# A Perceiver block on one core: one pool of PSUM banks, a later output projection, V evicted in one piece

**Trace summary.** How to read it: one execution, slowest core, us unless ns; L and a number is a source line. 1 busy time by engine, 2 the same in 40 slices (tenths; PEclk the granted TensorE clock), 3 DMA queues, 4 the chain that set the end, 5 groups by cost and what they waited for, 6 DMA issues and landing times.

```text
span 1190.7 us, 21987 instructions
## 1 busy us (share of the span) xinstructions
PE 1033.6 (87%) x6940; PEld 879.4 (74%) x6940; DVE 738.5 (62%) x1400; ACT 491.0 (41%) x1073; POOL 443.7 (37%) x571
## 2 busy tenths in 40 slices
PE   0898888987889989789889888988878999999996
PEld 0887767866777877578778777777756888888885
DVE  3677676767777676654646456554555766566654
ACT  2665455544655555442333223333236322222221
POOL 1354444444444443211101101010012866776672
PEclk9999999999999999897899999888877999999999
DMA  5522234212333334204323323222222111111101
GB/s 163 160 78 64 72 94 120 72 58 87 106 90 101 88 96 128 73 25 159 94 77 111 89 75 104 69 74 72 74 69 109 41 54 37 45 54 54 45 27 48
DMA packets 83324, 96.86 MB, mean 81 GB/s; under 512 B 25121, under 2 KB 43122, under 8 KB 82930
## 3 DMA queue, kind: packets, MB, share of 16 engines
q1 hardware_dynamic: 82576, 95.03, 26.3%
q10 hardware_dynamic: 578, 0.13, 0.1%
q0 software_dynamic: 32, 0.02, 0.0%
HBM read 80.39 MB, written 12.66 MB: 78 GB/s over the span
## 4 chain that ended last, share of the span: by engine, by line
PE 71%; DVE 10%; issue 9%; ACT 5%; POOL 1%; DMA 1%; ACTq 1%; DVEq 1%; SPq 0%; POOLq 0%
PE bank L241 55%; PE bank L216 9%; PE bank L237 5%; DVE f L230 3%; ACT f L227 2%; DVE f L504 1%; PE bank L212 1%; PE bank L526 1%; ACT f L903 1%; DVEq L74 1%; ACT f L900 1%; ACTq L74 1%; ACT f L409 1%; DMA f<-in_L_attn_WO_dram 1%; DVE f L467 1%
## 5 line engine op out<-in xcount | busy, mean ns | idle before, releaser
L241 PE MATMUL bank<-f,f 128*128 128x512 f32 (+3 forms) x4776 | 812.9, 331 | 63.3 <-DVE f L230 22.9
L241 PEld LDWEIGHTS bank<-f,f 128*128 128x128 f32 (+1 forms) x4776 | 639.9, 185 | 173.3 <-issue 54.1
L230 DVE TENSOR_TENSOR f<-bank,f 128x512 fp32r<-128x512 f32 x308 | 206.1, 686 | 188.6 <-ACT f L227 186.5
L216 PE MATMUL bank<-f,f 128*128 128x128 f32 x1152 | 172.8, 280 | 65.5 <-DVE f L616 28.9
L227 ACT ACTIVATE f<-bank 128x512 fp32r<-128x512 f32 x308 | 177.4, 593 | 95.2 <-PE bank L216 88.5
L216 PEld LDWEIGHTS bank<-f,f 128*128 128x128 f32 x1152 | 134.6, 143 | 92.9 <-issue 33.5
L937 POOL TENSOR_TENSOR f<-f,f 128x512 f32<-128x512 f32 x32 | 33.4, 1043 | 270.5 <-DVE f L934 270.5
L1155 ACT ACTIVATE f<-bank 128x512 f32<-128x512 f32 x64 | 38.4, 599 | 178.7 <-PE bank L241 178.7
L1178 POOL TENSOR_TENSOR f<-f,f 128x512 f32<-128x512 f32 x62 | 79.8, 1288 | 65.3 <-DVE f L1174 65.3
L465 POOL TENSOR_TENSOR f<-f,f 128x512 f32<-128x512 f32 x32 | 42.0, 1314 | 159.5 <-ACTq L74 106.2
L237 PE MATMUL bank<-f,f 128*128 128x256 f32 x546 | 78.6, 292 | 11.0 <-DVE f L230 6.1
(11 more groups left out here) (88 smaller groups left out, 878.8 us busy)
## 6 DMA issues: line engine op xcount, KB each, us to landing
f<-in_ctx_dram SPq DMA_DIRECT2D x83, 256.0 KB, 2.9
f<-x_scratch SPq DMA_DIRECT2D x64, 256.0 KB, 3.0
f<-in_x_dram SPq DMA_DIRECT2D x32, 256.0 KB, 3.2
x_scratch<-f SPq DMA_DIRECT2D x32, 256.0 KB, 2.0
f<-in_L_ffn_W_fc_dram SPq DMA_DIRECT2D x32, 256.0 KB, 2.7
f<-in_L_ffn_W_proj_dram SPq DMA_DIRECT2D x32, 256.0 KB, 3.3
f<-in_ktab_dram SPq DMA_DIRECT2D x83, 64.0 KB, 1.9
out_dram<-f SPq DMA_DIRECT2D x16, 256.0 KB, 2.0
```

What stands on the lines that cost most here:

```text
L216: f = lambda e, i=i, a=a: e.transpose(dst[:, i, :], a, ident[0:rows, 0:rows])
L230: return maybe("dve", lambda e: e.tensor_tensor(lo, src, hi.bitcast(F32), ALU.subtract), sem(name + "_lo"), waits, when)
L241: f = lambda e, i=i, a=a, b=b: e.matmul(dst, a, b, start=(first and i == 0), stop=(last and i == n - 1), skip_group_check=check)
```

**Starting point.**

| | before |
|---|---|
| time, median of 3 runs | 1193.63 us |
| time of the profiled execution | 1192.47 us |
| span of the profile | 1190.7 us |
| PE busy, whole span | 1033.6 us (87%) |
| DVE / ACT / POOL busy | 738.5 / 491.0 / 443.7 us |
| PE busy in 550 to 850 us | 262.9 of 300 us |
| PE busy in 850 to 900 us | 35.7 of 50 us |
| PE busy in 950 to 1150 us | 200.0 of 200 us |
| chain of waits: PE / DVE / issue / ACT | 71% / 10% / 9% / 5% |
| DMA packets under 512 bytes | 25121 of 83324 |

**Computes.**

```python
x = x + xattn(_layernorm(x), ctx_1024, mask, rms_scale, q_w, kv_w, out_w)   # 4 heads, 1 KV head, 1601 keys, masked
x = x + attn(_layernorm(x), WQ, WK, WV, WO)                                 # 16 heads of 32, causal over 64 tokens
x = x + ffn(_layernorm(x), W_fc, ln_w, ln_b, W_proj)                        # weights quantized to -1, 0, 1

# attn
Q, K, V = (heads(WQ), heads(WK), heads(WV))          # x @ W, split in 16 heads
score = einsum('bhqd,bhkd->bhqk', Q, K) / sqrt(32) + causal_mask
score = exp(score - max(score)); score = score / sum(score)
return einsum('bhqk,bhkd->bhqd', score, V) @ WO

# ffn
h = gelu(einsum('btd,hd->bth', x, absmean(W_fc)), approximate=False)
return einsum('bth,dh->btd', layernorm(h, ln_w, ln_b), absmean(W_proj))
```

**Patch.** It does three things. All banks come out of one list from self attention on: `take()` gives the one that was returned first, `give()` puts a bank at the end of the list, at the place in the program where its last reader is laid out. The output projection moves in its slot from 3.55 to 4.45, which is behind weight sums (3.9), probabilities times V (4) and Q/K products (4.1). V is evicted whole by one ScalarE instruction into a larger `Vt`, and four transfers instead of two lay it out in `Vb`; they move all of V instead of half of it, in pieces of 128 bytes as before.

```diff
-    bank_m, bank_s, bank_p, bank_e = ring((0, 1)), ring((2, 3)), ring((5, 4)), ring((6, 7))
+    gfree, pool = {}, []
+    def take():
+        return pool.pop(0)
+    def give(k, freed):
+        gfree[k] = freed
+        pool.append(k)
...
     def s2_start():
         for k in range(4):
-            gfree[k] = tok["early"]
+            give(k, tok["early"])
...
     def s2_late():
-        gfree[5], gfree[6], gfree[7] = done["lgout"], done["pt", 2 * nb - 1], done["enc", nb - 1]
-        gfree[4] = misc[0]
+        give(5, done["lgout"])
+        give(6, done["pt", 2 * nb - 1])
+        give(7, done["enc", nb - 1])
+        give(4, misc[0])
...
     def s2_v(i):
-        k = bank_m()
+        k = take()
...
-        for h, x in ((0, 0), (64, 1)):
-            f = lambda e, h=h, x=x: e.activation(own[h:h + 64, :, :, x, x, :], src[h:h + 64, :, :, x, :], ACT.Copy)
-            t1 = op("act", f, sem("a_V"), [tk, tok["v0"], *d2("pv", i - 2)])
-        for h, x in ((0, 1), (64, 0)):
-            f = lambda e, h=h, x=x: e.activation(Vt[h:h + 64, w, :, :, :], src[h:h + 64, :, :, x, :], ACT.Copy)
-            t2 = op("act", f, sem("a_V"), [tk, *tok["lg"], *d2("vx", i - 2)])
-        gfree[k] = [t2]
-        for h, x in ((0, 1), (64, 0)):
-            tx = dma(own[64 - h:128 - h, :, :, x, 1 - x, :], Vt[h:h + 64, w, :, :, :], f"a_vx{w}",
-                     [t2, tok["v0"], *d2("pv", i - 2)])
-        tok["vx", i] = [tx]
-        tok["v", i] = [t1, tx]
+        src = Vt[:, w, :, :, :].rearrange("p b c (x f) -> p b c x f", x=2)
+        tv = op("act", lambda e: e.activation(Vt[:, w, :, :, :], bank[k][:, :].rearrange(
+            "p (c b g) -> p b c g", c=4, b=2), ACT.Copy), sem("a_V"),
+                [tk, *tok["lg"], *d2("vx", i - 2)])
+        give(k, [tv])
+        for h in (0, 64):
+            for x in range(2):
+                tx = dma(own[64 * x:64 * x + 64, :, :, x, h // 64, :], src[h:h + 64, :, :, x, :], f"a_vx{w}",
+                         [tv, tok["v0"], *d2("pv", i - 2)])
+        tok["vx", i] = tok["v", i] = [tx]
...
-        at(s + 8, 3.55, lambda i=i: s2_O(i))
+        at(s + 8, 4.45, lambda i=i: s2_O(i))
```

More of the change, by code:

```diff
@@ L574, in stage_O @@
         last = i == ni - 1
-        k = bank_m() if last else NM
+        k = take() if last else NM
         tk = products(bank[k][:, :], terms, "s_o",
@@ L583, in stage_O @@
         if last:
-            gfree[k] = [to]
+            give(k, [to])
         else:
@@ L740, in few @@
     sP = late(2, 8, 64)
-    Vt, caush = late(2, 2, 4, 32), late(64)
+    Vt = late(2, 2, 4, 64)
+    late.at = CONST + EARLY + LATE - 1024
+    caush = late(64)
     late.at = CONST + EARLY + 8192
@@ L852, in ln_T @@
         tok["xnT", i] = [tt]
-        gfree[k] = split("n_XT", dst, dsth, dstl, [tt, *free])
-        tok["XT", i] = gfree[k]
+        tok["XT", i] = split("n_XT", dst, dsth, dstl, [tt, *free])
+        give(k, tok["XT", i])
     def store(i, dst_d, k, tk):
@@ L867, in s2_T @@
         ln_T(i, XT[0][:, u % 2, :, v * 128:(v + 1) * 128],
-             XT[1][:, u % 2, :, v * 128:(v + 1) * 128], bank_m(),
+             XT[1][:, u % 2, :, v * 128:(v + 1) * 128], take(),
              [*tok["early"], *d2("proj", u - 2)])
     def s2_qk(u, which, c):
-        k = bank_m()
+        k = take()
         w = 1 - which
@@ L881, in s2_qk @@
         o = (QT, KT)[which][:, u % 2, c, :]
-        gfree[k] = [op("act", lambda e: e.activation(o, bank[k][:, 0:256], ACT.Copy), sem("a_QK"),
-                       [tk, *tW[w], *tok["early"], *d2("sc", 2 * u - 3)])]
-        tok["qk", u] = gfree[k]
+        tok["qk", u] = [op("act", lambda e: e.activation(o, bank[k][:, 0:256], ACT.Copy), sem("a_QK"),
+                           [tk, *tW[w], *tok["early"], *d2("sc", 2 * u - 3)])]
+        give(k, tok["qk", u])
     def s2_v(i):
         u, v = i // 2, i % 2
-        k = bank_m()
+        k = take()
         terms = []
@@ L895, in s2_v @@
         tok["proj", u] = [tk]
-        src = bank[k][:, :].rearrange("p (c b x f) -> p b c x f", c=4, b=2, x=2)
         w = i % 2
         own = Vb[:, w, :, :, :].rearrange("p b c (x s f) -> p b c x s f", x=2, s=2)
-        for h, x in ((0, 0), (64, 1)):
-            f = lambda e, h=h, x=x: e.activation(own[h:h + 64, :, :, x, x, :], src[h:h + 64, :, :, x, :], ACT.Copy)
-            t1 = op("act", f, sem("a_V"), [tk, tok["v0"], *d2("pv", i - 2)])
-        for h, x in ((0, 1), (64, 0)):
-            f = lambda e, h=h, x=x: e.activation(Vt[h:h + 64, w, :, :, :], src[h:h + 64, :, :, x, :], ACT.Copy)
-            t2 = op("act", f, sem("a_V"), [tk, *tok["lg"], *d2("vx", i - 2)])
-        gfree[k] = [t2]
-        for h, x in ((0, 1), (64, 0)):
-            tx = dma(own[64 - h:128 - h, :, :, x, 1 - x, :], Vt[h:h + 64, w, :, :, :], f"a_vx{w}",
-                     [t2, tok["v0"], *d2("pv", i - 2)])
-        tok["vx", i] = [tx]
-        tok["v", i] = [t1, tx]
+        src = Vt[:, w, :, :, :].rearrange("p b c (x f) -> p b c x f", x=2)
[8 more added lines that the diff above has]
+        tok["vx", i] = tok["v", i] = [tx]
     def s2_scores(i, r):
@@ L915, in s2_scores @@
         if x == 0:
-            tok["ks", i, b] = bank_s()
+            tok["ks", i, b] = take()
         k = tok["ks", i, b]
@@ L932, in s2_scores @@
                 sem("a_msk"), [tk, tok["caus"], *tok["lg"], *d2("ptT", i - 1, b), *d2("den", i - 1, b)])
-        gfree[k] = [tm]
+        give(k, [tm])
         tn = op("dve", lambda e: e.tensor_reduce(nm2[:, b, :], sP[:, b, :, :], AX.X, ALU.max, negate=True),
@@ L944, in s2_PT @@
     def s2_PT(i, b):
-        k = bank_p()
+        k = take()
         tt = transposes(bank[k][:, :].rearrange("p (c k) -> p c k", c=4),
@@ L949, in s2_PT @@
         tok["ptT", i, b] = [tt]
-        gfree[k] = [op("act", lambda e: e.activation(PT2[:, b, :], bank[k][:, :], ACT.Copy),
-                       sem("a_PT"), [tt, *tok["late"], *d2("pvr", i - 1, b)])]
-        tok["pt", i, b] = gfree[k]
+        tok["pt", i, b] = [op("act", lambda e: e.activation(PT2[:, b, :], bank[k][:, :], ACT.Copy),
+                              sem("a_PT"), [tt, *tok["late"], *d2("pvr", i - 1, b)])]
+        give(k, tok["pt", i, b])
         td = op("dve", lambda e: e.tensor_reduce(dn2[:, b, :], sP[:, b, :, :], AX.X, ALU.add), sem("a_rc"),
@@ L959, in s2_PV @@
     def s2_PV(i, b):
-        k = bank_e()
+        k = take()
         for c in range(4):
@@ L976, in s2_PV @@
         tok["en", i] = tok["enr", i, b] = [t]
-        gfree[k] = [t]
+        give(k, [t])
     def s2_ET(i):
-        k = bank_m()
+        k = take()
         dst = bank[k][:, :].rearrange("p (c r) -> p c r", c=4)
@@ L984, in s2_ET @@
         tok["enT", i] = [tt]
-        gfree[k] = split("a_ET", dst, ET2[0][:, :, :], ET2[1][:, :, :], [tt, *tok["late"], *d2("o2", i - 1)])
-        tok["ET", i] = gfree[k]
+        tok["ET", i] = split("a_ET", dst, ET2[0][:, :, :], ET2[1][:, :, :], [tt, *tok["late"], *d2("o2", i - 1)])
+        give(k, tok["ET", i])
     def s2_O(i):
-        k = bank_m()
+        k = take()
         terms = []
@@ L1022, in w_gamma @@
                                                  ALU.mult, ALU.add), sem("f_gm"), [tg])
-        gfree[k] = [tg]
+        give(k, [tg])
         tok["gam"] = [op("dve", lambda e: e.tensor_scalar(gam[:, 2:4], gam[:, 0:2], -1.0, None, ALU.mult),
@@ L1058, in w_T @@
             o = WPb[:, (t % 4) * 4:(t % 4) * 4 + 4, (t // 4) * 128:(t // 4) * 128 + 128]
-        gfree[k] = [op("act", lambda e: e.activation(o, dst, ACT.Copy), sem("f_W"),
-                       [tt, *tok["late"]])]
-        tok["wb", m] = gfree[k]
+        tok["wb", m] = [op("act", lambda e: e.activation(o, dst, ACT.Copy), sem("f_W"),
+                           [tt, *tok["late"]])]
+        give(k, tok["wb", m])
     for i in range(ni):
@@ L1121, in few @@
     XF = [late(2, 4, 128, dt=F32R), late(2, 4, 128, dt=F32R)]
-    bank_h, bank_t, bank_o = ring((2, 3)), ring((5, 4)), ring((6, 7))
     def s3_WF(n):
@@ L1151, in s3_h @@
             terms += [(XF[0][:, u, c, :], w), (XF[1][:, u, c, :], w)]
-        k = bank_h()
+        k = take()
         tk = products(bank[k][:, :], terms, "f_h", [tok["WF", n], *tok["XT", ni + i], *gfree[k]])
         g = gg[i % 3][:, n * 512:(n + 1) * 512]
-        gfree[k] = [op("act", lambda e: e.activation(g, bank[k][:, :], ACT.Gelu),
-                       sem("f_gelu"), [tk, *tok["sc_end"], *d2("gT", i - 3)])]
-        tok["gelu", i, n] = gfree[k]
+        tok["gelu", i, n] = [op("act", lambda e: e.activation(g, bank[k][:, :], ACT.Gelu),
+                                sem("f_gelu"), [tk, *tok["sc_end"], *d2("gT", i - 3)])]
+        give(k, tok["gelu", i, n])
         tok["h", i] = [tk]
@@ L1183, in s3_T @@
     def s3_T(i, n):
-        k = bank_t()
+        k = take()
         tt = transposes(bank[k][:, :].rearrange("p (c r) -> p c r", c=4),
@@ L1188, in s3_T @@
         prev = d2("p", i, n - 2) if n > 1 else d2("p", i - 1, n + 2)
```

(9 more changed lines are left out.)

**Predicted.** TensorE was taken to set the pace in self attention. Waits of 25 us, first tiles 2 and clock 4 make 31 us, less 1 for colliding transfers: 1163 us predicted, range 1146 to 1182 us.

**Effect.** New time over old: 0.9544, so faster.

| | before | after |
|---|---|---|
| time, median of 4 runs each | 1190.66 us | 1137.62 us (1134.23 to 1141.79) |
| ratio of the times | | 0.9544, 95% interval 0.9498 to 0.9589 |
| time of the profiled execution | 1192.47 us | 1141.79 us |
| span of the profile | 1190.7 us | 1140.0 us |
| start of the first eviction of transposed probabilities | 555.5 us | 558.2 us |

The kernel became faster by 53 us. The two lowest rows cut the traces at the same work: from the first eviction of transposed probabilities (L950 before, L946 after) to the first gelu (L1155, L1150). This stretch took 349.1 us before and 297.9 us after, which is 51.2 us less; what lies ahead of it took 2.7 us more and the rest 2.2 us less, which gives the 50.7 us between the two spans.

What follows compares the result with a forecast made beforehand.

Steps and rivals of the forecast that it cites:

- the clock term: Self attention: fewer TensorE gaps give back some clock; 30 us at most, of which 4 us were counted.
- the two terms of waits: Self attention: 10.4 us of transpose waits for V's eviction plus 15 us of split waits go, 25 us on the path.
- The bank term: Self attention: the pool gives the transpose of the attention output another bank, taking away 10.4 us of waits for V's eviction.
- The projection term: Self attention: the later projection puts other products behind the split in 12 of 16 tiles; 15 of 21.8 us of waits go.
- The rival on transfers: Self attention: V's small transfers delay layernorm loads, VectorE makes masks and splits late, 1.5 us a tile; 1208 us, slower 0.03.
- Two small terms: First tiles before 560 us add about 2 us; in the feed-forward part, with TensorE fully busy, the pool brings nothing.

**Why the prediction missed its range.**

The kernel takes 1137.62 us after the change instead of 1190.66; 1163 us was predicted, with 1146 us as the lowest. The direction was right; the gain was 53 us instead of about 31. (The forecast's own terms, 25, 2 and 4 us less 1, are 30 us, which from 1193.63 us is 1163.6.)

**Main cause.** From the first eviction of transposed probabilities to the first gelu the trace shrank from 349.1 to 297.9 us, which is practically the whole difference between the two traces. 31.9 us of this are idle time of TensorE that went (50.6 to 18.8 us). The other 19.3 us are busy time (298.5 to 279.2 us) for the same products: behind the gaps the granted clock had stood at its lower level, 1.2 GHz, in part of the tiles. With only the gaps of the kernel before filled with products that are thrown away, and its banks, evictions and dependences kept, the kernel went from 1192.99 to 1174.86 us (8 to 26 us by the interval), this stretch's clock from 0.87 to 0.94, and the program's own 351 products of 128x512 from 109.1 to 93.1 us; so about 18 us of the time hang on the clock behind these gaps. Of the three parts, two carry the gain: with the four rings of banks alone put back the kernel took 1156.32 us, with the projection alone put back at its old place 1152.6 us.

**The step that failed: the clock term.** The prediction read a clock of 0.86 from 750 to 800 us, put the whole loss at 30 us at most, and counted 4 of them, with no reason given for so small a share. In the trace of the kernel before, the windows of one tile had 1.00 up to 827 us, TensorE busy for 1.43 of 3.80 us, then 0.50 for 6 us, and 0.98 after. The fall came behind the gaps which the change was to remove, and it went with them: the clock was 0.92 from 575 to 850 us before and 0.99 from 580 to 815 us after, and 19.3 us of busy time went where 4 were counted. What low clock is left stands mostly at the two ends of the stretch: 0.52 up to 575 us and 0.72 from 850 us on before, 0.59 up to 580 us and 0.75 from 815 us on after. Windows of 3 us, or the time of one and the same row of products (8.15 us for the projection and the 20 products behind it in one tile, 5.37 us in another, behind the same waits), would have pointed to this before. The clock term alone does not carry the forecast out of its range: with 15 us more for it, it would be 1148 us; the two terms of waits below were short by 6.5 us together. The Trainium skill, in "TensorE: Matmul & The Clock Gate", section "A second HAM failure mode: psum-queue depth-cycling", tells of frequent short idle times between groups of matmuls that make the clock swing between its two levels. This trace agrees, with 0.50 and 1.00 as the two levels within 10 us; going round the banks is not by itself what did it here, since filling the gaps, with the four rings kept, was enough.

**The bank term was right, and a little small.** 10.4 us were predicted, the waits of a transpose for V's last eviction (L903). They went entirely. Not counted were 3.7 us of transposes and weight work that waited for Q/K evictions (L882) in the same ring, and these went too. With the four rings alone put back the kernel took 1156.32 us, 18.7 us more, though not by waits for V: transposes waited again for the V eviction (3.2 us, less than before since it is one instruction) and for Q/K evictions (6.1 us); TensorE's idle time was 8.9 us and its busy time 6.8 us more than with the pool. Behind two gaps of 2.32 us the same 36 products took 4.76 and 5.68 us, against 3.20 us where no gap was.

**The projection term was right in kind.** 15 of 21.8 us of waits for the two halves of a split were predicted to go. In the stretch 17.8 of 23.7 us went. With the projection alone put back at its old place the kernel took 1152.6 us, with 13.2 us more idle time.

**V evicted whole is the smallest part.** The four short evictions of 0.38 us each became one of 0.59 us (8.3 us for 14). With the four pieces and two transfers alone put back the kernel took 1142.86 us; its ratio to the kernel before, 0.9586 (0.9518 to 0.9653), is not apart from that of the whole change, 0.9544 (0.9498 to 0.9589). The late projection has Q/K products in front of it, which hide most of the later split: TensorE's idle time rose by 3.2 us only.

**The rival on transfers did not come.** It said that V's doubled small transfers would delay the loads for layernorm, with VectorE standing behind them. Packets under 512 bytes rose from 25121 to 42017 and VectorE's waits for these loads in the stretch from 4.4 to 7.6 us. V's own transfers still landed in a median of 2.1 us, and TensorE has no wait for a transfer among its rows; VectorE was busy for 195.8 of 297.9 us and had room to catch up. The price put on this rival, 1208 us, does not follow from its own terms either: 1.5 us in each of 16 tiles are 24 us, which is 1218 us.

**Two small terms.** 2 us were to come from the first tiles ahead of this stretch, and it began 2.7 us later instead; the kernel before with filled gaps, unchanged up to there, began it 2.1 us later than before too, so this is most likely spread between executions. The feed-forward part brought nothing, as predicted: TensorE is busy for 50.00 of 50 us there at clock 1.00, before and after.

**The parts do not add up one by one.** Undone singly they cost 15.0, 18.7 and 5.2 us, 38.9 us in all, against 53 us for all three. What fits is that most of the clock's part comes back only with longer gaps: with the projection alone put back, gaps of 0.94 to 1.46 us stood ahead of it and TensorE's busy time did not rise at all (275.2 against 279.2 us). This is argued and not shown: which part alone would have ended the loss was not run.

**What to carry to other kernels.**

When TensorE sets the pace, price a gap by what runs behind it too: compare the same group of products behind gaps in several tiles, and look at the granted clock in windows of a few us around it, not in an average over 50 us. If the low clock sits right behind the gaps, expect it to go with them. Products that are thrown away, put in the gaps, separate the clock from the wait in one run. Expect the clock to differ between executions of one kernel: in seven runs the kernel before took 1182 us at a mean granted clock of 0.963 and 1191.68 to 1199.02 us at 0.949 to 0.953.

**What the runs showed of the hardware.**

Short gaps were enough for the lower clock level. In the kernel before, two of 1.53 and 0.85 us, with 1.2 us of small products between, put the clock at 0.50 for about 6 us behind them in the tile at 828 us, though TensorE had been busy without a pause in the 3 us before; the same pair at 727.70 us did not. Single gaps of 2.02 us did so at 639 us (7.44 us for 48 products, clock 0.50 from 639.1 to 642 us) and not at 598 us (5.96 us).

```profile
598.64 5.96 PE L241 MATMUL bank<-f,f 128*128 128x512 f32 x48 [2.02 <-DVE f L230]
639.11 7.44 PE L241 MATMUL bank<-f,f 128*128 128x512 f32 x48 [2.02 <-DVE f L230]
```

Single gaps of about 1.5 us were enough too. The kernel after still has two in the middle of the stretch, ahead of Q/K products (1.57 us at 725.42 us and 1.49 us at 766.50 us): the clock was 0.62 and 0.59 for the 3 us behind them, and the 24 products took 5.97 and 5.96 us, against 4.42 us at 704.25 us, where no gap was.

```profile
704.25 4.42 PE L241 MATMUL bank<-f,f 128*128 128x256 f32 x24
725.42 5.97 PE L241 MATMUL bank<-f,f 128*128 128x256 f32 x24 [1.57 <-DVE f L230]
```

With the projection alone put back, behind gaps of 1.15, 1.19 and 1.46 us, it ran at full rate (5.36 to 5.37 us for a row of 32 products, clock 1.00). What decides between places with equal gaps stays open.
